# Attention of the second and third sequence as straight code instead of a loop of two passes

### What is the reference?

```python
# x (4, 1024, 128): B = 4 sequences of L = 1024 tokens, D = 128, 16 heads of 8, 8 experts of hidden size 512
def reference(...):
    xn = _layernorm(x)
    s = attn(xn)      # below
    g = _silu(ffn(xn))
    return x + s * g

def attn(x, Wqkv, bqkv, Wout, bout):
    qkv = (x @ Wqkv + bqkv).reshape(B, L, 3, 16, 8)
    q, k, v = (qkv[:, :, 0], qkv[:, :, 1], qkv[:, :, 2])
    scores = jnp.einsum('bqhd,bkhd->bhqk', q, k) / math.sqrt(8)
    bias = -jnp.abs(pos[None, :] - pos[:, None])
    scores = scores + slopes[None, :, None, None] * bias[None, None]
    probs = jax.nn.softmax(scores, axis=-1)
    out = jnp.einsum('bhqk,bkhd->bqhd', probs, v).reshape(B, L, D)
    return out @ Wout + bout

def ffn(x, ...):
    # second layernorm with gamma, beta; softmax gate; top 2 of 8 experts;
    # each expert: gelu(xn @ w1 + b1) @ w2 + b2, weighted sum, + residual
    ...
```

### What was edited?

On each of the four engines the loop over b = 1, 2 becomes a loop of the program that writes the kernel: the body is emitted twice, with b a constant, so its semaphore values and addresses are constants too, and no register or jump is left in it. The work, its order on each engine, the buffers and the waits stay as they were. The loops in the experts' part remain.

```diff
--- before.py
+++ after.py
@@ -486,7 +486,7 @@   (SyncE)
                          w1.rearrange("e d h -> d e h")).then_inc(weights_in, 16)
             sp.dma_start(w2_sb[:].rearrange("p (m d) -> p m d", d=D),
                          w2.rearrange("e (c p) d -> p (e c) d", p=P)).then_inc(weights_in, 16)
-            with sp.Fori(1, MOE_AT) as b:
+            for b in range(1, MOE_AT):
                 attention(b, False)
@@ -694,7 +694,7 @@   (ScalarE)
                 if step[1] == ROUTE_EXP_AT:
                     act.wait_ge(shifted, 1)
                     nc.scalar.activation(route_tile(0), logits, ACT.Exp).then_inc(route_exp, 1)
-            with act.Fori(1, MOE_AT) as b:
+            for b in range(1, MOE_AT):
                 for step in steps_of(b, False):
                     attention_step(*step, False)
@@ -1060,7 +1060,7 @@   (VectorE)
             attention(0, False, routing=True)
-            with dve.Fori(1, MOE_AT) as b:
+            for b in range(1, MOE_AT):
                 attention(b, False)
@@ -1335,7 +1335,7 @@   (PE)
             attention(0, False, routing=True)
-            with pe.Fori(1, MOE_AT) as b:
+            for b in range(1, MOE_AT):
                 attention(b, False)
```

### What does the profiler show before the change?

One profiled execution on the slowest core, in us unless ns is written; L12 is line 12 of the kernel. 1 busy time (PEld: TensorE's weight loads), 2 busy tenths in 40 slices (PEclk: granted clock), 3 DMA queues, 4 the chain that ended last, 5 costly groups with the idle time before them and its releaser, 6 DMA issues.

```text
span 1005.2 us, 26077 instructions
## 1 busy us (share of the span) xinstructions
PE 896.5 (89%) x9354; PEld 460.3 (46%) x9355; DVE 866.6 (86%) x1696; ACT 644.2 (64%) x924; POOL 271.2 (27%) x274
## 2 busy tenths in 40 slices
PE   4789698898989999999699999989999998999977
PEld 2564233342423334343234334349999972433433
DVE  7989989999999999999599999994444459999994
ACT  6630077677667777777477777765555575777954
POOL 5650000000006773000000000002222237777672
PEclk9875589999999999999799999999999999999978
DMA  9799500221348341230303030302222241111311
GB/s 200 219 326 274 95 1 13 49 45 18 61 162 255 97 111 49 38 62 5 61 3 60 5 58 7 57 21 64 66 63 65 66 100 39 43 44 33 102 42 43
DMA packets 55537, 78.43 MB, mean 78 GB/s; under 512 B 9409, under 2 KB 33766, under 8 KB 55190
## 3 DMA queue, kind: packets, MB, share of 16 engines
q1 hardware_dynamic: 46776, 55.00, 23.5%
q0 software_dynamic: 8304, 21.64, 6.7%
q10 hardware_dynamic: 346, 0.28, 0.1%
HBM read 44.38 MB, written 32.51 MB: 76 GB/s over the span
## 4 chain that ended last, share of the span: by engine, by line
PE 49%; DVE 37%; issue 9%; ACT 2%; DMA 1%; DVEq 1%; SPq 0%; ACTq 0%
DVE half_max L907 25%; PE ps L1252 16%; PE ps L1183 11%; PE ps L1352 7%; PE ps L1361 6%; DVE xn L751 2%; ACT work L668 2%; PE ps L1231 2%; PE ps L1192 2%; DVE half_max L917 1%; PE ps L1205 1%; DVE stats L737 1%; PE ps L1165 1%; PE ps L1345 1%; PE ps L1271 1%
## 5 line engine op out<-in xcount | busy, mean ns | idle before, releaser
L668 ACT ACTIVATE work<-ps 128x1024 f32<-128x1024 f32 x512 | 496.5, 1024 | 264.7 <-PE ps L1214 167.5
L907 DVE TENSOR_REDUCE half_max<-ps 128x1 f32<-128x512 f32 x948 | 594.6, 681 | 30.6 <-PE ps L1183 14.1
L1183 PE MATMUL ps<-kf,qf 60*128 60x512 bf16 (+4 forms) x1392 | 263.7, 314 | 42.7 <-DVE half_max L907 31.9
L1252 PE MATMUL ps<-work,vg 128*32 128x512 f32 x2048 | 276.7, 612 | 0.8 <-ACT work L668 0.8
L1183 PEld LDWEIGHTS ps<-kf,qf 60*128 60x128 bf16 x1392 | 73.1, 93 | 309.0 <-DVE half_max L907 296.2
L1205 PE MATMUL ps<-qf,kf 63*128 63x512 bf16 (+4 forms) x1536 | 178.1, 310 | 12.2 <-issue 9.2
L570 POOL DMA_DIRECT2D slot_y<-slot_out x71 | 38.3, 540 | 395.1 <-DVE slot_out L1085 394.9
L710 ACT ACTIVATE work<-ps,bias_cols 128x128 f32<-128x128 f32 x284 | 81.2, 368 | 63.3 <-PE ps L1352 63.2
L1214 PE MATMUL ps<-ahead_sb,diag 64*128 64x64 f16 x1536 | 83.3, 191 | 0.0
L1205 PEld LDWEIGHTS ps<-qf,kf 63*128 63x128 bf16 x1536 | 64.9, 95 | 35.9 <-issue 12.4
L1085 DVE TENSOR_TENSOR slot_out<-ps,b_bc 128x128 f32<-128x128 f32 x71 | 20.7, 291 | 66.4 <-PE ps L1361 65.0
(11 more groups left out here) (157 smaller groups left out, 758.7 us busy)
## 6 DMA issues: line engine op xcount, KB each, us to landing
qf<-q_dram SPq DMA_DIRECT2D x64, 192.0 KB, 5.5
kf<-k_dram SPq DMA_DIRECT2D x32, 192.0 KB, 6.7
slot_x<-picked POOLq DMA_DIRECT2D x1, 4608.0 KB, 15.5
slot_in<-slot_x SPq DMA_DIRECT2D x71, 64.0 KB, 1.8
slot_y<-slot_out POOLq DMA_DIRECT2D x71, 64.0 KB, 1.8
xn<-in_L_attn_x SPq DMA_DIRECT2D x8, 512.0 KB, 5.8
vg<-v_dram SPq DMA_DIRECT2D x16, 236.0 KB, 6.8
v_dram<-work POOLq DMA_DIRECT2D x3, 944.0 KB, 8.7
```

Source lines behind the costliest of these rows:

```text
L668: nc.scalar.activation(probs[:, at % SLOTS, 2 * pair:2 * pair + 2, :].rearrange("p h q -> p (h q)"), ps[:, 2 * pair:2 * pair + 2, :].rearr ...
L907: reduce(half_max[:, hg % 2, qt * GH + h, half:half + 1], ps[:, bank, :], AX.X, ALU.max).then_inc(s_free, 1)
L1183: i = mm(bank[:, a - first:z - first], qf[rows, hg, pair, BEFORE if past else AFTER, qt * P:(qt + 1) * P], kf[rows, hg, pair, a:z], start= ...
L1252: i = mm(ps[32 * h:32 * h + 32, O_BANK, :], vg[:, hg, col:col + 32], probs[:, at % SLOTS, h, :], start=kt == 0, stop=kt == KT - 1)
```

### How fast was the old version?

| | |
|---|---|
| time, median of 3 runs | 1006.01 us (1005.13 to 1007.5) |
| the profiled execution | 1007.1 us, its span 1005.2 us |
| PE busy (L1183, L1205, L1252 and others) | 896.5 us, 89% of the span |
| DVE busy (L907 alone 594.6 us) | 866.6 us, 86% |
| ACT busy (L668 alone 496.5 us) | 644.2 us, 64% |
| mean granted TensorE clock | 0.943 of full speed |
| instruction queues q8 and q14 | 73 packets with 1.20 MB, 38 packets with 0.31 MB |
| chain that ended last | PE 49%, DVE 37%, issue 9%, ACT 2% |

### What was expected?

The prediction took PE and VectorE together to bound sequences 1 and 2. Removing the jump was to save 12.1 us, with register work and added code at nothing: 1006.0 - 12.1 = 993.9, likeliest 994.0 us, range 991.5 to 997.5.

### Did it help?

New time over old: 0.9869, so faster.

The kernel after takes 993.52 us (median of 4 runs, 993.4 to 995.38), the kernel before 1005.57 us (median of 4 runs, 1003.49 to 1007.5). The ratio is 0.9869 with a 95% interval of 0.9845 to 0.9893: 12.05 us less between the medians. The forecast was 994.0 us.

What follows compares the result with a forecast made beforehand.

Steps and rivals of the forecast that it cites:

- the difference between the group with the jump and an ordinary group: Where the first pass ends and the second begins: 55.30 - 43.20 = 12.1 us, all expected to go.
- The register work: In the loop body of sequences 1 and 2: removing register instructions was expected to give nothing.
- the 7.45 and 1.72 us of PE's idle time: Between the two passes: PE's waits of 7.45 and 1.72 us come from the jump to the loop's head.
- all engines stood still together: Between the two passes: the engines stop together, so the whole 12.1 us lies on the path that sets the end.
- 3 us of slower matmuls behind the idle stretch: Group between the passes: clock 0.88 instead of 1.00, PE busy 43.99 instead of 40.99 us; expected to vanish.
- The step that missed: Third sequence: written-out code must be brought in once more, where the loop was taken to bring in nothing.
- the rival in which the added code comes in too slowly: Third sequence: 64 steps each wait 0.2 us, 12.8 us, ending at 1006.7 us; chances 0.03 same, 0.02 slower.
- the cost of the added code: Third sequence: bringing in the written-out code was expected to cost nothing, or a microsecond at most where code runs out.

### Why was the prediction right?

The main cause of the 12 us is that the loop's jump from its end to its head, 64 attention steps back, stopped the engines until code had been brought in anew, while loads of 1.4 MB of features and values filled the DMA engines. Written out, the head group (16 steps) around this place takes 43.80 us instead of 55.28, and the groups beside it take 43.2 us in both kernels.

**The size and place of the gain.** The prediction took the difference between the group with the jump and an ordinary group, 12.1 us, as wholly on the path that sets the end, and forecast 994.0 us. The kernel went from 1005.57 to 993.52 us, 12.05 us between the medians. The group itself gave 11.5 us: it had been expected to fall to 43.2, and fell to 43.80. The 0.6 us that stay at the change of sequence are also there with the loads five steps later (43.79), so that the loads come just then isn't their cause; what is was not tried. Measured between VectorE's first and last row maximum (L923), 12.4 us are gone, so 0.9 us came from outside this group. Outside it the four traces in which PE keeps its long loop take 768.4 to 770.0 us between those maxima, and the four in which it doesn't 766.6 to 768.3. Traces of either kind differ by more than 0.9 us, so whether the loop has a part in it was not settled. That the total came within 0.5 us of the forecast is partly luck: the forecast had 0.6 us too much in the group and nothing outside it.

**The register work.** The prediction expected nothing from the register work that vanishes (1870 executed instructions fewer), since groups inside the loop were as long as written-out ones. That held: an ordinary group takes 43.20 us before and after, with VectorE busy for 41.92 and 41.94 us of it.

**The jump as the reason.** The prediction put the 7.45 and 1.72 us of PE's idle time down to the jump, and that is where they came from: with PE's loop alone kept the kernel took 1007.11 us against 1007.05 of the kernel before on the same chip (ratio 1.0011, 0.9993 to 1.0028), with waits of 7.22 and 1.98 us. But it saw one cause where there are several.

- Not every jump costs this. An empty two-pass loop on PE at the same place of the written-out kernel, among the same loads, left PE idle for 0.18 us and the kernel at 993.37 us. What costs here is the jump to code 64 steps back. Each of PE's two waits ends shortly after a packet of the first instruction queue, which carries PE's code: in the kernel before the packets start at about 492.6 and 496.4 us, and PE's waits end at 495.82 and 498.63, 3.2 and 2.3 us later. In "Runtime: NRT & Kernel Launch", section "Instruction fetch mechanics", the Trainium skill says that a taken branch whose target lies outside what the engine holds of its code forces a DMA fetch before it can go on. These packets and the two runs (PE's long loop kept, and the empty loop) agree with that.
- The fetch met other traffic. Loads of features and values took all DMA engines from 486 to 494.5 us, and PE stood from 488.4 to 495.8. With all loops kept and these loads started five steps later, PE's first wait was 3.24 us instead of 7.45, the group 50.23 us instead of 55.28, and the kernel 1002.93 us instead of 1007.05 on the same chip. From PE's silence to the start of its packet of code it was 0.5 us instead of 4.2. The same delay of the loads left the group of the written-out kernel at 43.79 us. So of the 11.5 us in the group, 5.05 were the collision and 6.44 the jumps themselves, each with its share of the slower clock, and writing the loops out removed both.
- PE's jump was enough for the whole loss, but it was not the only one that could hold the kernel up. With PE written out and the other loops kept, VectorE stood at its own jump for 3.85 us, and the kernel took 1000.07 us, a ratio of 0.9932 where the whole change has 0.9869: about half of the gain. That all engines stood still together, as the prediction said, was right as seen in the trace; but the trace of before puts VectorE's idle time down to PE and hides that VectorE would have stood there anyway.

**The clock.** The prediction counted 3 us of slower matmuls behind the idle stretch as part of the gain. That held: PE's busy time in the group fell from 43.97 to 40.84 us and its mean granted clock rose from 0.88 to 1.00. After the stop PE had run at 0.50, 1.2 GHz, from 492 to 504 us; in the kernel after it never stops there and stays at 1.00, 2.4 GHz.

**The step that missed.** The prediction said that the change adds code that has to be brought in once more for the third sequence, against nothing at all in a loop. The loop brought its code in on each pass. These are the packets of the first instruction queue in the kernel before, between 316 and 488 us, the first pass, and between 500 and 673 us, the second:

```profile
q8 instruction: 17, 0.28, 0.7%
```

```profile
q8 instruction: 17, 0.28, 0.7%
```

Written out, it has 16 packets from 316 to 488 us and 15 from 488 to 661. Over the whole kernel the two instruction queues moved 73 and 38 packets before and 68 and 27 after: straight code needed fewer packets here, not more. So the rival in which the added code comes in too slowly, with an end at 1006.7 us, had no ground in this kernel. The miss did no harm to the forecast, as the cost of the added code had been put at nothing, or a microsecond at most.

### What carries over to other kernels?

A long loop may bring its code in again on each pass, which shows as instruction packets in every pass, and then its edge can stop the engine. Here PE stood for 5.0 us with empty DMA engines and for 9.2 us with full ones, and its busy time grew by 2 to 3 us at the lower clock. Compare the group with the edge to an ordinary one; if the loop can't be written out, keep large loads away from the edge; if it can, do it on every engine that is near the limit, since the next slowest jump takes over (a ratio of 0.9932 with PE's loop alone written out, 0.9869 with all). A loop as short as the empty one tried here, which left PE idle for 0.18 us, can stay.

### What did the runs show of the hardware?

A jump of an engine can wait on data traffic that has nothing to do with it: the first wait at the same jump took 7.45 us of PE's time with the DMA share at 1.0 and 3.24 us with it at 0.05 or less. Nearly all of the difference lies before the packet of code starts, 4.2 against 0.5 us after PE has fallen silent. I had not expected either that straight code would need fewer packets of instructions than a loop (95 against 111). In the experts' loops, with shorter bodies, PE is idle for only 0.92 us at a pass's start in the kernel before:

```profile
702.21 0.33 PE L1345 MATMUL ps<-ident,slot_in 128*128 128x128 f32 x1 [0.92 <-issue]
```

There the queues of instructions show no packet between 700 and 796 us.
